# Products that nobody reads, between the scores and the maxima of the second attention

**Trace summary.** How to read it: one execution, slowest core, us unless ns; L and a number is a source line. 1 busy time by engine, 2 the same in 40 slices (tenths; PEclk the granted TensorE clock), 3 DMA queues, 4 the chain that set the end, 5 groups by cost and what they waited for, 6 DMA issues and landing times.

```text
span 2322.8 us, 39833 instructions
## 1 busy us (share of the span) xinstructions
PE 1902.5 (82%) x14136; PEld 1351.3 (58%) x14136; DVE 1679.9 (72%) x4128; ACT 1111.7 (48%) x3149; POOL 844.3 (36%) x766
## 2 busy tenths in 40 slices
PE   1796588978897898888897898878897798777798
PEld 1465356844576456755685467745685467655464
DVE  8895796578947795679847895769757894735355
ACT  3463166435663466435652456435653466334343
POOL 0563274316613363316513462326521662311000
PEclk8997799979997999979997999889997999879799
DMA  3000010401030010402040011202040012324000
GB/s 131 15 1 10 10 64 6 130 11 38 36 110 26 21 62 6 130 10 74 1 123 13 24 60 50 86 16 68 1 130 15 18 56 86 121 78 121 10 14 23
DMA packets 72491, 116.56 MB, mean 50 GB/s; under 512 B 7822, under 2 KB 46870, under 8 KB 71782
## 3 DMA queue, kind: packets, MB, share of 16 engines
q1 hardware_dynamic: 66758, 100.90, 13.6%
q0 software_dynamic: 5536, 13.12, 1.9%
HBM read 94.66 MB, written 18.28 MB: 49 GB/s over the span
## 4 chain that ended last, share of the span: by engine, by line
DVE 38%; PE 36%; issue 12%; ACT 6%; POOL 6%; DMA 2%; SPq 0%; DVEq 0%; POOLq 0%; ACTq 0%
PE bank L1501 33%; DVE work L530 11%; DVE bank L539 5%; DVE work L548 3%; DVE work L528 3%; ACT work L1056 3%; POOL hid L1411 2%; DVE max L841 2%; PE bank L1505 2%; POOL work L1391 1%; ACT act_row L1056 1%; POOL work L1386 1%; DVE acc L750 1%; DMA hid<-y_sorted,slot_id 1%; DVE norm_t_st L460 1%
## 5 line engine op out<-in xcount | busy, mean ns | idle before, releaser
L1501 PEld LDWEIGHTS bank<-work 128*128 128x128 f32 (+2 forms) x5152 | 386.5, 199 | 163.7 <-issue 161.2
L1501 PE MATMUL bank<-work 128*128 128x128 f32 (+2 forms) x5152 | 417.5, 306 | 50.5 <-DMA work<-in_wo 26.2
L1056 ACT ACTIVATE work<-bank 128x512 f32<-128x512 f32 (+1 forms) x560 | 247.0, 519 | 276.0 <-PE bank L1501 243.6
L530 DVE TENSOR_TENSOR work<-bank,table_space 64x512 f32<-64x512 f32 x512 | 352.2, 688 | 6.8
L1379 POOL TENSOR_TENSOR work<-work 128x512 f32<-128x512 f32 x128 | 163.5, 1278 | 328.4 <-DVE work L530 228.0
L1056 ACT ACTIVATE work<-work 128x512 f32<-128x512 f32 (+1 forms) x338 | 196.7, 618 | 139.6 <-DVE work L618 67.6
L1056 ACT ACTIVATE work<-work,negmax 128x128 f32<-128x128 f32 x512 | 199.2, 390 | 100.2 <-DVE negmax L550 100.2
L1386 POOL TENSOR_TENSOR work<-sb_ident,nrm 128x512 f32<-128x512 f32 x128 | 133.3, 1041 | 279.0 <-ACT nrm L1056 279.0
L1501 PE MATMUL bank<-work,table_space 128*128 128x512 f32 x256 | 140.4, 630 | 90.0 <-DVE negmax L550 59.5
L528 DVE TENSOR_TENSOR work<-bank,table_space 128x512 f32<-128x512 f32 x256 | 173.9, 679 | 31.7 <-POOL work L1391 18.2
L1056 ACT ACTIVATE hid<-bank,w_ring 128x128 f32<-128x128 f32 x480 | 136.3, 370 | 123.4 <-PE bank L1501 123.3
(11 more groups left out here) (300 smaller groups left out, 3425.1 us busy)
## 6 DMA issues: line engine op xcount, KB each, us to landing
w_ring<-in_w_routed SPq DMA_DIRECT2D x120, 514.0 KB, 4.7
x_quad<-x_sorted SPq DMA_DIRECT2D x24, 256.0 KB, 2.9
y_sorted<-y_quad SPq DMA_DIRECT2D x24, 256.0 KB, 4.4
x_T<-in_x_T POOLq DMA_DIRECT2D x9, 256.0 KB, 3.1
x_row<-in_x_row POOLq DMA_DIRECT2D x9, 256.0 KB, 3.8
ctx_T<-in_ctx_T SPq DMA_DIRECT2D x8, 256.0 KB, 2.7
work<-in_ctx_row SPq DMA_DIRECT2D x8, 256.0 KB, 3.0
out<-act_row SPq DMA_DIRECT2D x8, 256.0 KB, 2.3
```

The source lines that it names most:

```text
L530: last = v.tensor_tensor(rows(wk[i + 1][o]), rows(src[p]), sinT[o, s].unsqueeze(1).broadcast_to([DH0, GB, N]), ALU.mult)
L1056: return nc.scalar.activation(o, i, f, **k)
L1501: return nc.tensor.matmul(o, l, r, start=start, stop=stop, skip_group_check=True)
```

**Timings so far.**

| | us |
|---|---|
| median of 3 runs | 2320.72 (2319.32 to 2329.82) |
| the profiled execution | 2324.63 |
| span of its profile | 2322.8 |
| TensorE busy in the span | 1902.5 (82%) |
| VectorE busy | 1679.9 (72%) |
| ScalarE busy | 1111.7 (48%) |
| mean granted clock of TensorE | 0.918 |

**Computes.**

```python
st = jnp.einsum('bthd,bshd->bths', Qt, Kt)
ss = jnp.einsum('bthd,bshd->bths', Qs, Ks)
score = jnp.concatenate([-sig * st, ss], axis=2) * SCALE
attn = jax.nn.softmax(score, axis=-1)
ctx = jnp.einsum('bths,bshd->bthd', attn, V).reshape(B, T, D)
return ctx @ Wout + bout
```

**Change tried.** A helper, `keep_clock(k)`, issues k products of the identity with the first 256 columns of `seq_T` into the first 256 columns of bank 6. It waits for nothing and signals nothing, and nobody reads the bank before `heads2` writes it anew. It is called at four places, with 14 products in all for each group.

```diff
+                def keep_clock(k):
+                    for _ in range(k):
+                        mm(bank[6][:, 0:2 * N], ident[:], seq_T[:, 0:2 * N])
                 scores2(0)
                 if more:
                     tokens_T(g, 1)
                     router_logits(g, 1)
+                keep_clock(2)
                 scores2(1)
+                keep_clock(3)
                 scores2(2)
                 turn_max(0)
+                keep_clock(2)
                 scores2(3)
+                keep_clock(7)
                 scores2_T(0)
                 turn_max(1)
                 scores2_T(1)
```

**Predicted.** VectorE was taken to set the pace in the second attention, with TensorE's steps between its own. Gains of about 32 us at a high clock, less a quarter for clock falls, left 23 us: 2298 us, range 2283 to 2318.

**Effect.** The edit saved 1.3% of the run time.

The changed kernel takes 2293.94 us (median of 4 runs, 2293.41 to 2295.34), the kernel before beside it 2322.97 us. The ratio is 0.9866, with a 95% interval of 0.9841 to 0.9890: faster by 1.1 to 1.6%. The prediction was 2298 us, 2283 to 2318.

A forecast was written before the change was run, and what follows sets the result against it.

The forecast's parts named there:

- VectorE as the pace: Second attention, each of eight groups: VectorE's sixteen maxima in fours of 2.49 us and a split set the pace.
- VectorE's wait for the third scores: Middle group, second attention: 1.09 us before the change; a gain of about 0.9 us if the clock stays high.
- the stretch from the start of the fourth set of maxima to the second split of the maxima: Middle group: selection, score products and turn behind the last maxima gain 2.1 us if the clock stays high.
- 0.43 us each: Added products in TensorE's gaps: estimated 0.43 us for one at the upper clock level, twice that at the lower.
- an overhang of 0.3 us: Before the second scores: the two added products overfill their gap by some 0.3 us; the others fit at high clock.
- the wait for the second scores: Middle group, second attention: 1.53 us before; a gain of about 0.95 us at high clock, less 0.3 overhang.
- a high clock throughout: Second attention, all eight groups: if the clock stays high, the gain is about 32 us in all.
- 3.7 us in six groups: Middle groups: about 0.95 and 0.9 us at second and third scores, 2.1 behind the last maxima, less 0.3.
- 2 to 2.5 in the first and the last: Second attention, first and last group: each gains 2 to 2.5 us if the clock stays high.
- 2 more in two groups where the clock had come back late: Second attention, two groups where the clock came back later: some 2 us more gain.
- A quarter was taken off: Deduction for the clock falling in part of the groups, delaying scores by about 2 us there; leaves 23 us.
- The way to the other side: Clock falls in all groups until the transposed scores; products overhang, losing 2 to 3 us a group: 2340 us; slower 0.08.

**Why the prediction was right, and where its sum was off.**

**The main cause.** The products keep TensorE's clock at its upper level through the second attention, and what TensorE does there between VectorE's steps becomes shorter: score products 1.17 us instead of 2.09, a set of four selections 1.02 instead of 1.87. That is worth 27.0 us in the eight groups (286.1 us before, 259.1 after), of a span that became 31.2 us shorter. With the same fourteen products cut to eight columns, the selection behind the last maxima took 1.87 us and the scores there 2.09 in every group, in the middle one at a clock of 0.50, and the kernel took 2328.63 us, beside 2324.4 before. So it was the clock, and not the filling of the gaps as such.

The Trainium skill, in "TensorE: Matmul & The Clock Gate", section "What's actually happening", says that "the default state is throttled, and activity releases the throttle". The trace agrees for the change: with products in the gaps the clock was 1.00 where it had been 0.50. With the eight-column products it shows no release in the middle group's gaps: in three windows in a row TensorE was busy 4.00 of 4.00 us by the records, at a clock of 0.50.

**What bounds the stretch.** The prediction read VectorE as the pace and TensorE's steps as standing between its steps. That held. In a middle group VectorE's wait for the third scores went from 1.09 to 0.18 us (0.9 predicted, 0.91 measured), and the stretch from the start of the fourth set of maxima to the second split of the maxima from 6.20 to 4.13 us (2.1 predicted, 2.07 measured).

**The price of the products.** They were put at 0.43 us each and said to fit, but for the two before the second scores, with an overhang of 0.3 us. Seven took 3.29 us, 0.47 each, and TensorE still waited 0.59 us for VectorE behind them. The overhang of the first two was larger. In the middle group the wait for the second scores fell from 1.53 to 1.07 us, a net gain of 0.46 where 0.95 less 0.3 had been predicted. In four groups the clock had still been high at the second scores before; there this wait rose, from 0.42 to 0.59 us up to 0.86 to 1.01.

**Two terms that cancelled.** With a high clock throughout the prediction put the gain at about 32 us; its own terms (3.7 us in six groups, 2 to 2.5 in the first and the last, 2 more in two groups where the clock had come back late) add up to 30 to 31. A quarter was taken off because the clock was expected to fall in part of the groups nevertheless, which left 23. It fell in none: every group from the first to the seventh took 32.7 to 32.8 us after the change. But the sum was too large. Only three groups were of the kind counted at 3.7 us, and they gained 3.5 us each. The two with the late return gained 4.8 each instead of 5.7, the remaining three 2.5, 2.5 and 1.9: 27 us together, beside the 23 predicted. So the mechanism was right, and that the total came so near is in part luck: a deduction of some 8 us for a fall that did not come covered a sum that was 3 to 4 us too large. The rest of the measured difference lies outside the attention, where two executions of the changed kernel took 2032.5 and 2043.2 us. The whole gain was 29.0 us in one comparison and 21.8 in a second.

**The way to the other side.** The prediction named it as the clock falling in all groups and returning only at the transposed scores, with products at the lower level that overhang. The runs show parts of it for parts of the change. Without the first two products the clock fell in seven of the eight groups, at the second scores or right behind them; the next three products then took up to 2.93 us instead of 1.56, VectorE waited up to 2.22 us for the third scores, and the kernel took 2316.06 us; there the clock was back by the fourth scores. With only the seven before the transposed scores, these took 4.0 to 5.3 us and left the selection without a wait; the kernel took 2315.78 us. The kernel before took 2324.4 us beside both. With all fourteen the clock fell in no group: the first two stand ahead of the place where it fell without them.

**What the prediction did not see.** The places depend on each other. Without the seven products before the transposed scores the early ones still gained their 6.5 us up to the fourth set of maxima, but the kernel took 2326.21 us, as much as before: TensorE idled 3.81 us, the clock fell there and in four groups came back later than in the kernel before, and the stretch from the second split to the end of the attention became 7.5 us longer in all.

**What to carry to other kernels.**

Where an engine off the pace has short steps between those of another, read the granted clock in that stretch and compare with a stretch of the same work at the other level; the difference, step by step, is what holding the clock is worth at most; what the added products overhang goes off it. Fill all gaps of the stretch or look at each remaining one: a gap left open later can give back what was gained earlier, and a product placed after the fall runs at the lower level and may delay the work behind it. Judge by the waits of the path and not by the mean clock, which rose from 0.918 to 0.926 in a kernel whose time did not change.

**What the runs showed that was not expected.**

- In the kernel with the added products cut to eight columns, three windows of 4.00 us in a row have TensorE busy 4.00 us by the records and a granted clock of 0.50. A record's busy time is not the clock's state.
- The kernel without the seven products before the transposed scores had a mean granted clock of 0.926 in its profile and took 2326.21 us, beside 2324.4 for the kernel before with 0.918 in its profile.
- The two products before the second scores lengthened the wait for these in four groups, by 0.3 to 0.6 us, and yet the second attention took 9.9 us more without them.
- The same kernel, the change, had 2032.5 and 2043.2 us outside the second attention in two profiles, and 259.1 and 259.2 inside it. The kernel before ranged from 2315.7 to 2331.3 us on one chip.
